# A post-norm transformer layer on one core: QKV started in pieces, output weights turned outside and split late, permutation moved to x1's store

### Which function is being tuned?

```python
# x (2, 2048, 1024); 32 query heads, 8 key/value heads, 32 wide
q, k, v = split(x @ w_qkv.T + b_qkv); q, k = rope(q), rope(k)
scores  = where(causal, q @ k.T / sqrt(32), -1e20)
att     = softmax(scores) @ v
x1      = layernorm(x + att @ w_o.T + b_o)
t       = gelu(einsum('bhd,hdm->bhm', x1[:, perm].reshape(-1, 16, 64), up))
t       = einsum('bhm,hmd->bhd', t, down).reshape(-1, 1024)
out     = layernorm(x1 + t[:, argsort(perm)])
```

### What does the change do?

In `project`, chunk 0 of x comes in 4 pieces, interleaved with the first two weight blocks, each split as it lands; TensorE's first product waits piece by piece. The biases and the rope tables load after them, and the other weight blocks are split between the first rope steps.

In `attend`, the weights arrive turned by the host; the gather and the 64 transposes are gone. Their 8 row blocks are loaded and split in the last 16 steps, in line with ScalarE's and VectorE's other work. Before step 0 only the maxima of the first query chunk are found; the other units of the first pair are dealt to steps 0 to 39. The masked maximum writes its unused result over its PSUM input instead of SBUF. A small scatter makes the inverse permutation `places`.

In `mix`, x and the bias load directly and the bias no longer needs a gather; the inverse of the softmax sums is loaded before the attention output; GpSimd scatters x1's rows by `places` (8 indirect transfers a chunk, as many as the gathers before). In `feed`, the row numbers of all chunks are made at the start and GpSimd no longer waits for its scatters.

```diff
 # project, sync engine
-            sp.dma_start(bqk[:, :], bias_qk).then_inc(bias_in, DMA)
-            sp.dma_start(bv[:, :], ...).then_inc(bias_in, DMA)
-            load_x(0)
+            for half in range(2):
+                load_w(half)
+                for i in range(half * FIRST_PIECES // 2, (half + 1) * FIRST_PIECES // 2):
+                    load_first(i)
+            sp.dma_start(bqk[:, :], bias_qk).then_inc(bias_in, DMA)
 ...
 # project, scalar engine (vector engine alike)
-            for n in range(2, 2 * NB):
-                split_w(n)
+            split_w(2)
+            split_w(3)
             for it in range(ITER):
 ...
+                        if n < NB - 2:
+                            split_w(2 * n + 4)
+                            split_w(2 * n + 5)
 # project, tensor engine
+                                if n == 0 and part == 0 and i % 3 == 0:
+                                    pe.wait_ge(w_split, k // (KT // 2) + 1)
+                                    pe.wait_ge(x_split, k * FIRST_PIECES // KT + 1)
 # attend: which units come before which step
-FIRST = [units_before(x) for x in range(TOTAL + 1)]
+HEAD = [(max(end - ROWS_AHEAD, 0), UNITS.index((0, ("rows", c))) + 1) for c, end in enumerate([0] + CHUNK_END[:-1])] \
+    + [(NSTEP, units_before(NSTEP))]
+def units_at_first(x):
+    for (x0, n0), (x1, n1) in zip(HEAD, HEAD[1:]):
+        if x <= x1:
+            return n0 + (n1 - n0) * (x - x0) // (x1 - x0)
+FIRST = [units_at_first(x) if x < NSTEP else units_before(x) for x in range(TOTAL + 1)]
 EARLY = FIRST[0]
 # attend, scalar engine, at the end of a step (vector engine alike, L714's place)
+                if WO_FROM <= x < TOTAL and x % 2 == 0:
+                    round_wo((x - WO_FROM) // 2)
 # attend, vector engine
-                    dve.tensor_tensor_reduce(scratch[:, bank, 0:w], ps_m[:, bank, 0:w], causal[:, CH - w:CH], 1.0, LOWEST,
+                    dve.tensor_tensor_reduce(ps_m[:, bank, 0:w], ps_m[:, bank, 0:w], causal[:, CH - w:CH], 1.0, LOWEST,
 # attend, tensor engine
-            pe.wait_ge(wo_gathered, KT * DMA)
-            for i, (k, m) in enumerate(WO_BANKS):
 ...
-                    ins = pe.transpose(ps_s[:, i % SB, t * P:(t + 1) * P], wo_in[:, m // P + t, k * P:(k + 1) * P], ident[:, :])
 # mix, sync engine
-                    load_att(c + 1)
                     if c + 1 == CPB:
                         sp.wait_ge(inverses_out, DMA)
                     load_inv(c + 1)
+                    load_att(c + 1)
 ...
-                if past:
-                    store(c - 1, (slot - 1) % ZS)
+                if more:
+                    load_x(c + 1)
 # mix, gpsimd: in place of gather(c + 1, ...)
+            def scatter(c, slot):
+                if c:
+                    pool.wait_ge(rows_ready, c)
+                for k in range(KT):
+                    if k % PIECE == 0:
+                        wait_apart(pool, norm.scaled, norm.scaled_at(c, k // PIECE), passed)
+                    pool.indirect_dma_start(x1_rows, bass.IndirectOffsetOnAxis(ap=rows[:, c, k:k + 1].bitcast(U32), axis=0),
+                                            z[:, slot, k, :], None).then_inc(stored[c % ZS], DMA)
 # feed, gpsimd
-                if c >= 2:
-                    scattered_chunk(c - 2)
```

More of the change, by code:

```diff
@@ L49 @@
 DMA = 16
+FIRST_PIECES = 4
 def ds(start, size):
@@ L96, in project @@
         w_split = sem("w_split")
+        first_x = [sem(f"first_x{i}") for i in range(FIRST_PIECES)]
         x_loaded = sem("x_loaded")
@@ L111, in project, with first_piece, pieces_to @@
         ITER = NCH // 2
+        def first_piece(tile, i):
+            return tile[:, i * KT // FIRST_PIECES:(i + 1) * KT // FIRST_PIECES, :]
+        def pieces_to(c):
+            return FIRST_PIECES + c
         def rows_of(n):
@@ L123, in load_x, with load_w @@
                 sp.dma_start(x_in[:, :, :], x_chunks[ds(c, 1)].rearrange("c (k p) t -> p (c k) t", p=P)).then_inc(x_loaded, DMA)
-            sp.dma_start(bqk[:, :], bias_qk).then_inc(bias_in, DMA)
-            sp.dma_start(bv[:, :], bias_v.rearrange("(a n) -> a n", a=1).to_broadcast([P, NKV])).then_inc(bias_in, DMA)
-            load_x(0)
-            for n in range(2 * NB):
+            def load_w(n):
                 if n >= 2:
@@ L132, in _, with load_first @@
                              .rearrange("(k p) n -> p k n", p=P)).then_inc(w_loaded[n % 2], DMA)
+            def load_first(i):
+                rows = slice(i * D // FIRST_PIECES, (i + 1) * D // FIRST_PIECES)
+                sp.dma_start(first_piece(x_in, i), x_chunks[0, rows, :].rearrange("(k p) t -> p k t", p=P)).then_inc(first_x[i], DMA)
             sp.sem_inc(qk_stored, 4 * DMA)
@@ L135, in _ @@
                 sp.sem_inc(v_stored[i], DMA)
+            for half in range(2):
[3 more added lines that the diff above has]
+            sp.dma_start(bqk[:, :], bias_qk).then_inc(bias_in, DMA)
+            sp.dma_start(bv[:, :], bias_v.rearrange("(a n) -> a n", a=1).to_broadcast([P, NKV])).then_inc(bias_in, DMA)
+            sp.dma_start(trig[:, 0, :], cos[:, 0:CH]).then_inc(trig_loaded, DMA)
+            sp.dma_start(trig[:, 1, :], sin[:, 0:CH]).then_inc(trig_loaded, DMA)
+            for n in range(2, 2 * NB - 3):
+                load_w(n)
             def load_trig(c):
                 tok = (c % CPB) * CH
-                if c:
-                    sp.wait_ge(rope_mul, c * QK_PAIRS + 2)
+                sp.wait_ge(rope_mul, c * QK_PAIRS + 2)
                 sp.dma_start(trig[:, 0, :], cos[:, ds(tok, CH)]).then_inc(trig_loaded, DMA)
@@ L163, in _ @@
                     store_qk(c, j)
+                    if c == 0 and j == 0:
+                        load_w(2 * NB - 3)
+                        sp.wait_ge(x_split, pieces_to(0))
+                        load_x(1)
+                        load_w(2 * NB - 2)
+                        load_w(2 * NB - 1)
                 if c + 1 < NCH:
@@ L169, in _ @@
                 if c + 2 < NCH:
-                    sp.wait_ge(x_split, c + 2)
+                    sp.wait_ge(x_split, pieces_to(c + 1))
                     load_x(c + 2)
@@ L175, in _ @@
                 sp.wait_ge(v_stored[i], DMA * (NCH * 2 + 1))
-            sp.wait_ge(x_loaded, DMA * NCH)
+            sp.wait_ge(x_loaded, DMA * (NCH - 1))
         @block.scalar
@@ L184, in split_x, with split_first @@
             def split_x(c, u):
-                act.wait_ge(x_loaded, (c + 1) * DMA)
+                act.wait_ge(x_loaded, c * DMA)
                 act.wait_ge(v_ready, c * 2)
                 act.activation(x_hi[:, u, :, :], x_in[:, :, :], ACT.Copy).then_inc(x_hi_done, 1)
[L189 to L192, removed]
-            for n in range(2, 2 * NB):
-                split_w(n)
+            def split_first(i):
+                act.wait_ge(first_x[i], DMA)
+                act.activation(first_piece(x_hi[:, 0, :, :], i), first_piece(x_in, i), ACT.Copy).then_inc(x_hi_done, 1)
+            for half in range(2):
+                split_w(half)
+                for i in range(half * FIRST_PIECES // 2, (half + 1) * FIRST_PIECES // 2):
+                    split_first(i)
+            split_w(2)
+            split_w(3)
             for it in range(ITER):
@@ L199, in _ @@
                         n = c * QK_PAIRS + j
-                        if j == 2 and c + 1 < NCH:
+                        if n < NB - 2:
+                            split_w(2 * n + 4)
+                            split_w(2 * n + 5)
+                        if j == (2 if c else 4) and c + 1 < NCH:
                             split_x(c + 1, 1 - u)
@@ L229, in split_x, with split_first @@
             def split_x(c, u):
-                dve.wait_ge(x_hi_done, c + 1)
+                dve.wait_ge(x_hi_done, pieces_to(c))
                 dve.tensor_tensor(x_lo[:, u, :, :], x_in[:, :, :], x_hi[:, u, :, :].bitcast(F32), ALU.subtract).then_inc(x_split, 1)
[L233 to L237, removed]
+            def split_first(i):
+                dve.wait_ge(x_hi_done, i + 1)
+                dve.tensor_tensor(first_piece(x_lo[:, 0, :, :], i), first_piece(x_in, i), first_piece(x_hi[:, 0, :, :], i).bitcast(F32),
+                                  ALU.subtract).then_inc(x_split, 1)
+            for half in range(2):
+                split_w(half)
+                for i in range(half * FIRST_PIECES // 2, (half + 1) * FIRST_PIECES // 2):
+                    split_first(i)
+            split_w(2)
+            split_w(3)
             dve.wait_ge(bias_in, 2 * DMA)
@@ L243, in _ @@
                         n = c * QK_PAIRS + j
-                        if j == 3 and c + 1 < NCH:
+                        if n < NB - 2:
+                            split_w(2 * n + 4)
+                            split_w(2 * n + 5)
+                        if j == (3 if c else 4) and c + 1 < NCH:
                             split_x(c + 1, 1 - u)
@@ L268, in _ @@
                     c = it * 2 + u
-                    pe.wait_ge(x_split, c + 1)
+                    if c:
```

(135 more changed lines are left out.)

13 lines of the change are left out of this document (3 added, 10 removed).

### Where does the old version spend its time?

How to read it: one execution, slowest core, us unless ns; L and a number is a source line. 1 busy time by engine, 2 the same in 40 slices (tenths; PEclk the granted TensorE clock), 3 DMA queues, 4 the chain that set the end, 5 groups by cost and what they waited for, 6 DMA issues and landing times. The chain is left out here.

```text
span 3396.4 us, 51287 instructions
## 1 busy us (share of the span) xinstructions
PE 3242.1 (95%) x18618; PEld 1952.6 (57%) x18618; DVE 2283.5 (67%) x4771; ACT 1600.4 (47%) x3022; POOL 2089.7 (62%) x1463
## 2 busy tenths in 40 slices
PE   6999997999999999999999999999999799996995
PEld 5888886555555555555555555555554588873442
DVE  3323223988888888888888888888885365653885
ACT  2111110366656656656656656665666122215873
POOL 2444433377777777777777777777777555541775
PEclk9999998799999999999999999999999899998997
DMA  4444344202102101101111111110100343424231
GB/s 156 125 149 123 113 133 125 82 17 64 48 19 63 51 24 55 51 28 50 51 39 39 51 45 32 51 52 27 51 30 20 124 130 129 152 75 149 100 124 75
DMA packets 157787, 256.64 MB, mean 76 GB/s; under 512 B 45824, under 2 KB 54272, under 8 KB 155744
## 3 DMA queue, kind: packets, MB, share of 16 engines
q1 hardware_dynamic: 145888, 215.61, 20.6%
q0 software_dynamic: 11648, 37.76, 3.4%
HBM read 153.70 MB, written 98.57 MB: 74 GB/s over the span
## 5 line engine op out<-in xcount | busy, mean ns | idle before, releaser
L593 ACT ACTIVATE probs<-ps_s 128x512 f32<-128x512 f32 (+3 forms) x2560 | 1193.5, 542 | 788.9 <-PE ps_s L752 628.1
L643 POOL TENSOR_TENSOR pairs<-probs 128x1024 f32<-128x1024 f32 (+2 forms) x640 | 1230.9, 1944 | 426.1 <-ACT probs L593 375.0
L671 DVE TENSOR_REDUCE part_max<-ps_m 128x1 f32<-128x512 f32 x1536 | 999.9, 684 | 90.0 <-PE ps_m L742 89.9
L752 PE MATMUL ps_s<-q_st,k_st 98*128 98x512 f32 (+3 forms) x2560 | 984.9, 397 | 7.6 <-ACT probs L593 6.1
L742 PE MATMUL ps_m<-k_st,q_st 96*128 96x512 f32 (+3 forms) x2560 | 912.0, 380 | 24.8 <-DMA ident<-identity 22.4
L752 PEld LDWEIGHTS ps_s<-q_st,k_st 98*128 98x128 f32 x2560 | 481.6, 189 | 557.2 <-ACT probs L593 263.8
L763 PE MATMUL ps_o<-probs,v_st 128*32 128x512 f32 (+3 forms) x5120 | 600.1, 541 | 0.6 <-POOL probs L627 0.5
L667 DVE CUSTOM_DVE_ANT_0 scratch<-ps_m,causal 128x128 f32<-128x128 f32 (+3 forms) x1024 | 483.3, 483 | 133.6 <-PE ps_m L742 131.0
L742 PEld LDWEIGHTS ps_m<-k_st,q_st 96*128 96x128 f32 x2560 | 492.1, 194 | 116.5 <-DVE part_max L671 26.2
L251 DVE SCALAR_TENSOR_TENSOR prod<-ps_qk,bqk,trig 128x512 f32<-128x512 f32 x160 | 109.0, 744 | 296.0 <-POOL halves L217 161.5
L772 PE MATMUL ps_m<-pairs,ones 128*32 128x512 f32 (+1 forms) x2560 | 306.0, 550 | 1.0 <-POOL pairs L643 1.0
(11 more groups left out here) (98 smaller groups left out, 3414.8 us busy)
## 6 DMA issues: line engine op xcount, KB each, us to landing
qk_halves<-halves SPq DMA_DIRECT2D x160, 256.0 KB
q_st<-qk_halves SPq DMA_DIRECT2D x64, 512.0 KB, 4.8
x_in<-x_chunks SPq DMA_DIRECT2D x8, 2048.0 KB, 11.4
q_st<-qk_halves SPq DMA_DIRECT2D x64, 256.0 KB, 3.3
att_o<-o_sb SPq DMA_DIRECT2D x64, 256.0 KB, 2.3
x<-z SPq DMA_DIRECT2D x32, 512.0 KB, 5.8
x<-x SPq DMA_DIRECT2D x32, 512.0 KB, 7.1
att<-att_o SPq DMA_DIRECT2D x7, 2048.0 KB, 8.3
```

What stands on the lines that cost most here:

```text
L593: act.activation(probs[:, x % RING, j, off:CH], ps_s[:, n % SB, off:CH], ACT.Exp, scale=HD ** -0.5).then_inc(exp_done, 1)
L643: pool.tensor_tensor(pairs[:, x // 2 % 2, heads, off:CH], probs[:, (x - 1) % RING, heads, off:CH], probs[:, x % RING, heads, off:CH], ALU. ...
L671: dve.tensor_reduce(part_max[:, j, t, g:g + 1], ps_m[:, bank, 0:w], AX.X, ALU.max).then_inc(m_used, 1)
L752: pe.matmul(ps_s[:, n % SB, off:CH], k_st[0:ROWS + 2, p % 2, kt * P:(kt + 1) * P], q_st[0:ROWS + 2, c, j, off:CH], start=True, stop=True). ...
```

### How fast was the old version?

| what | value |
| --- | --- |
| median time | 3398.03 us |
| profiled execution: its own time, its span | 3398.17 us, 3396.4 us |
| busy share of the span: TensorE, VectorE, ScalarE, GpSimd | 95%, 67%, 47%, 62% |
| first TensorE product of `project`, `mix`'s w_o product, `feed` | at 24.3, 2666.4, 3091.4 us |
| first row maximum and first exponential of `attend` | at 587.0 and 643.5 us |
| VectorE's wait for the gathered output bias at the start of `mix` | 9.4 us, then its first addition at 2686.1 us |

### Did it help?

New time over old: 0.9947, so faster.

The changed kernel takes 3382.4 us at the median of five executions (3372.9 to 3385.5) against 3398.0 before: 15.6 us less between the medians and 18.1 between the means, which give the ratio of 0.9947 (95% interval 0.9936 to 0.9958). That is 17 us above the forecast. Its profiled execution took 3372.86 us with a span of 3371.1, the shortest of the five; a second one, with nothing edited, took 3379.6 with a span of 3377.9. The table compares when the stages pass the same points.

A forecast was written before the change was run, and what follows sets the result against it. TensorE, never idle inside the stages, was taken as the bound, so the change pays at the seams where it waits: -15 - 21 + 4 - 6 + 6 - 1 = -33 us, so 3365 us, range 3350 to 3380.

The forecast's parts named there:

- QKV, forecast -15: Start of project: the first pair ends some 9 us sooner and TensorE's second wait, 6.6 us, goes: about -15 us.
- Start of the attention, forecast -21: Start of attend: transposes go and some 35 us of VectorE's maxima move into pair 0, which ends 21 us sooner.
- the forecast's own 14 us of products: Pair 0 of attend: the extra products moved into it cost TensorE some 14 us.
- 13 for the transposes: Start of attend: the transposes, which take 13 us after the maxima, go.
- slow PSUM writes: Masked maxima in attend: 0.5 us longer each would add 8 us in each of 16 pairs, about 3490 us; slower: 0.04.
- End of the attention, forecast +4: End of attend: eight roundings of about 1 us in ScalarE's queue give back some 4 us.
- Start of `mix`, forecast -6: Start of mix: VectorE's 9.4 us wait for the gathered bias, which held TensorE's banks, goes: about -6 us.
- Seam to `feed`, forecast +6: Seam from mix to feed: four stores in 3.75 us become eight scatters 1.28 us apart after the last scaling: +6 us.
- the forecast's -1 for them: mix and feed together: -6 at mix's start, +6 at the seam, -1 for feed's waits, mostly over already.

### Why was the prediction right and wrong?

The direction was right, the size was not: -33 us forecast, about -18 measured, outside the range. The main cause of the 18 us is the earlier start of QKV: put alone into the kernel before, it takes 15.0 us off. The new `mix` and `feed` alone leave the time where it was (ratio 1.0002). That leaves a few us for the attention's part, from which the forecast had expected 17 (-21 at its start, +4 at its end): from its first row maximum to its end it gained 9.4 and 4.3 us in two profiles of the changed kernel, of executions of 3372.9 and 3379.6 us.

What failed is the price of the places to which the change moves work. In the second of these profiles, which is near the mean of all eleven executions (3380.2), pair 0 of the attention came out 6.1 us above the forecast, the seam from `mix` to `feed` 4.8, the attention's end 4.6 and pairs 1 to 14 2.0; other places were 3.0 us better. Together that is the 14.5 us between -33 and that profile's -18.5.

**QKV, forecast -15: right.** TensorE's first product comes at 8.5 us instead of 24.3, and the 6.6 us wait behind the weight splits goes. Three shorter waits of 1.8 to 2.3 us remain in chunk 0, one for chunk 1 of x, now loaded later; in four other profiles that one is 3.4 to 3.6 us, with the clock at 0.50 for 3 to 7 us behind it, and over all profiles the gain lies between 12 and 17 us.

**Start of the attention, forecast -21: the step that failed.** From the first row maximum to the end of pair 0 it was 185.4 us before and 168.3, 168.7, 170.5 and 173.4 in four profiles with the new dealing of the maxima: -12 to -17. The forecast took 44 us off the stretch ahead of the first score product and so let pair 0 behind it grow by 23, since 35 us of VectorE's work and TensorE products worth 14 us move into it. The first part was right: 56.6 us became 13.7, in one profile 14.7. The second was too small: pair 0 grew from 128.8 us to 154.6, 155.0, 156.9 and 158.7, by 26 to 30. VectorE's part was sized rightly (139.9 us busy instead of 105.2), but by its records TensorE was busy for 153.9 of the 154.6 us and set the pace. What the sum left out is TensorE's clock, which the forecast named only for the stretch ahead. Before the change it was at its upper level in all of that stretch; now the granted clock is 0.50, the lower of its two levels, for the first 21.7, 22.5, 27.1 and 31.2 us of it, in the same order of profiles. Half of that time, 11 to 16 us, and the forecast's own 14 us of products give 25 to 30 us, an estimate that meets each of the four within 1 us. No run changed the clock alone, so this is an account that fits and not a test. With the row maxima dealt as before the change, and all else changed, the whole was 174.8 us, with 4.6 us at the lower level behind the first score product. So the transposes, gather and splits ahead of it were worth 10.6 us, where the forecast had 13 for the transposes, and the dealing 1.4 to 6.5, where 8 were left for it.

**Steady pairs, forecast nothing, with slow PSUM writes as the strongest way to a loss: nearly right.** The masked maximum went from 483 to 498 ns and its accumulator read from 82 to 140; VectorE's time a pair from 101.4 to 103.0 us. Pairs 1 to 14 lost 2.0 us in all.

**End of the attention, forecast +4: mis-sized.** The last chunk took 43.9 us before and 49.6 and 52.6 after: +6 to +9. With the splits of the output weights moved to the middle of the attention it took 45.6. The forecast counted only ScalarE's eight roundings. It left out that VectorE's subtractions and GpSimd hold each other up, so that GpSimd's 21 instructions took 40.1 us instead of 36.8, and that the clock fell in the chunk (0.93 and 0.87 in the mean instead of 1.00). How much each of the three cost was not measured apart. The first two subtractions of that chunk in the first profile, with GpSimd's two additions beside them:

```profile
2578.01 1.22 DVE L785 TENSOR_TENSOR wo_lo<-wo_in,wo_hi 128x1024 fp32r<-128x1024 f32 x1
2578.10 6.66 POOL L713 TENSOR_TENSOR pairs<-probs 128x1024 f32<-128x1024 f32 x2 [2.21 <-ACT probs L663]
...
2579.48 3.07 DVE L785 TENSOR_TENSOR wo_lo<-wo_in,wo_hi 128x1024 fp32r<-128x1024 f32 x1
```

With the splits moved away, the same two additions of GpSimd took 4.70 us.

**Start of `mix`, forecast -6: right.** VectorE's 9.4 us wait for the bias went and the stage's products took 6.6 us less (377.0 for 383.6), 7.6 less in two other profiles.

**Seam to `feed`, forecast +6: mis-sized, and shown by a run.** From the last output product to the first feed-forward product it was 41.4 us before, 52.4 after: +11.0. With plain stores in place of the scatters it was 42.8, and the whole kernel 11.0 us faster than the changed one (3366.5 against 3377.5). The forecast had counted the train of eight issues, 1.28 us apart (measured 1.26), and that was nearly right: from the last scaling to the end of the last issue it is 7.2 us instead of 0.4, +6.8. It left out three other terms. GpSimd's drain at the end of the stage ends 5.3 us behind the last scatter's record, 3.5 us after its data has landed, and `feed` begins 5.5 us behind that record where it began 3.6 behind the last store: +1.9. GpSimd's last sums queue behind the scatters of the chunk before and end 2.3 us behind the last addition instead of 1.3: +1.0. The norm's two sets of products take 1.4 us longer (1.93 and 10.09 us instead of 1.13 and 9.48), as they do with plain stores: more of them run while the clock is at 0.50. `feed`'s first product then comes 0.2 sooner. That the new `mix` and `feed` alone came out near the forecast's -1 for them is luck: in that run's profile the start of `mix` gained 7.6 us and the seam cost 10.8.

In sum for the first profile: QKV and the hand-over -18.6, pair 0 -17.1, pairs 1 to 14 +2.0, the end of the attention +5.7, its hand-over and `mix` -6.0, the seam +10.9, the feed-forward stage -2.2: -25.3. In the second profile (-18.5) QKV, pair 0 and the end of the attention are 2 to 3 us longer each, with the clock at 0.50 for 3.4, 5.3 and 6.7 us longer; longer executions, up to 3390 us, were not profiled.

### What carries over to other kernels?

Work taken out of a seam goes somewhere: price the place it goes to as carefully as the wait that it removes, with the engines that work beside it there. A train of indirect transfers that was free in the middle of `mix` cost its whole length at the stage's end, and a drain behind it, so the last chunk deserves its own way out. Where work is moved to a place at which TensorE's clock is still at its lower level, count that place at half speed: here 22 to 31 us at 0.50 go with 11 to 16 us of pair 0, by the estimate above.

### What did the runs show of the hardware?

- The time from the first row maximum to the clock's rise, and to the end of pair 0, in four profiles: 35.4 us and 168.3, 36.2 and 168.7, 40.7 and 170.5, 45.9 and 173.4. Each microsecond longer at the lower level went with nearly half a microsecond more.
- Where a subtraction of two SBUF tensors on VectorE met GpSimd's work, both got longer: the split of one shape took 1.2 to 3.07 us, two additions of GpSimd together 6.66 us instead of 4.70, its work for the last chunk 40.1 us instead of 36.8. The Trainium skill, GPSIMD Engine Reference, section Specifications, says that GpSimd shares its SBUF interfaces with VectorE and contends with instructions of two SBUF inputs; the trace agrees, by those numbers.
- An indirect transfer's record of 0.96 us on GpSimd is not its duration: its data landed 1.7 us behind the end of the record. The Trainium skill, Perfetto Trace Analysis, section DMA Instruction — SWDGE (GPSIMD), says that such a record ends when the descriptors are made; the trace agrees, since the landing comes 2.7 us from the issue at the median.
- GpSimd's drain at the end of a stage ended 5.3 us behind the last scatter's record in each of five profiles that have the scatters at the end of `mix`, 3.5 us after the data had landed. With plain stores there the drain took 1.4 us and was over before the last scaling. What it waits for after the landing is not shown.
